# Attention over 64 steps: the last 16 steps written out on all engines, without the work for steps 64 and 65

## Chip, cores and metric

One core of one Trainium2 chip runs the whole program. The metric is the device time in microseconds; less is better. Measured three times, the kernel before takes 4761.25 us in the median (4761.22 to 4762.66).

## What is computed

Two transformer layers over one sequence of 4096 tokens with 256 features, each with an attention and a feed-forward part. The change touches the attention of the first layer only, which in the reference is

```python
q = _split_heads(x @ Wq.T + bq)          # 16 heads of 16 features
k = _split_heads(x @ Wk.T + bk)
v = _split_heads(x @ Wv.T + bv)
scores = jnp.einsum('hbnd,hbmd->hbnm', k, q) * SCALE
attn = jax.nn.softmax(scores, axis=-1)
out = jnp.einsum('hbnm,hbmd->hbnd', attn, v)
```

So for each of 4096 rows of k there are scores with 4096 columns of q; a softmax over the columns; and the weighted sum of v. What follows (projection, a routed and a shared feed-forward part, a linear attention with gates, a mixture of 64 experts) is not changed.

## The kernel before

The program is a sequence of phases with a barrier of all engines between them: setup, q/k/v of layer 0, the attention phase, and the later stages. Each phase has one instruction stream per engine, ordered by hand; the engines are tied by semaphores that count up. A wait for a count that depends on a loop's variable is worked out by register instructions on the engine that waits.

**Steps.** The attention phase takes the heads in pairs (HPAIRS = 8, the heads of a pair on two halves of the partitions, index e) and the 4096 rows of k in blocks of 512 (NB = 8). A step is one pair and one block: STEPS = 64. A step takes the 4096 columns of q in MC = 32 chunks of 128.

**Two passes of scores.** The softmax wants the maximum of each row ahead of its exps. So the scores are made twice. `units_a` (line 798, matmuls L795) makes scores for a later step into PSUM tile A, with rows of k on the partitions; VectorE's `unit_max` (L908) takes the maximum of each 1024-wide piece into PM, and `block_max` (L915) the negated maximum of the block. GpSimd splits that into parts (`shift_parts`, L939 to L951) and SyncE copies them as extra rows under the keys (`load_shift`, L750, L756). Then `unit_s` (L808) and `unit_fine` (L816, bf16) make the scores once more into the three banks of SB, turned, with the maximum already taken off by those rows. ScalarE takes the exp (L885) into PR. `values` (L828) multiplies PR with VH (v and a column block of ones) and adds up in PV. At a step's end ScalarE copies PV to OS (L896) and GpSimd stores it (L967) as NUM and DEN.

**Order on TensorE.** `step(two, hp, nb)` runs q = 2, 4, ... 32; I call one such pass a turn, 16 of them make a step. A turn issues, in this order: one A pair, two S matmuls (both heads), the third S, the second A pair, 8 values matmuls, 4 fine matmuls, 8 values matmuls. The A pairs run ahead: in the turns q = 2 to 20 they are units 12 to 31 of step t + 1, and in q = 22 to 32 units 0 to 11 of step t + 2 (LEAD = 10). The S matmuls of q = 32 are already the first of step t + 1. ScalarE's `step` likewise does the exps 4 to 63 of step t and then 0 to 3 of step t + 1.

**Loops.** `in_steps` (L711) runs TensorE and ScalarE: a hardware loop of HPAIRS // 2 = 4 rounds of two head pairs, 16 steps each. Since every step looks ahead, in the last round A is made for steps 64 and 65, and S and four exps for step 64, which do not exist; nobody uses them. VectorE has its own loop over two blocks (L922), and after it the maxima of step 64 and 12 units of step 65. SyncE and GpSimd already have a loop of three rounds and the last 16 steps written out behind it (L777, L979). SyncE in `step` loads the keys for step t + 3 (`load_k`, 18 transfers, L727 and L732), at nb = 0 the queries of the next pair (`load_q`), then the shift rows of step t + 1, and in the last 16 steps behind that copies of weights for the later stages (L786).

Of the kernel before, what the change touches and what calls it, by code (L numbers as in the profile page):

```python
# [25 lines left out]
NB = T // TB  # L26
# [567 lines left out]
MC = T // P  # L594
HPAIRS = HEADS // 2
STEPS = HPAIRS * NB
# [10 lines left out]
LEAD = 10  # L607
# [58 lines left out]
def attention_phase(nc, d, K, V_all):  # L666
# [5 lines left out]
    with ExitStack() as ctx:  # L672
# [35 lines left out]

        def in_steps(eng, body):

            with eng.Fori(0, HPAIRS // 2) as two:  # L711
                for hp in range(2):
                    for nb in range(NB):
                        body(two, hp, nb)

        def number(two, hp, nb):
            return two * (2 * NB) + (hp * NB + nb)
# [2 lines left out]
        with nc.Block() as block:  # L720
            @block.sync
            def _(sp):
                def load_stack(dst, name, parts, pair, cols, signal):
                    for e in range(2):
                        for r, j in enumerate(parts):
                            at = e * HALF + r * HD
                            sp.dma_start(dst[at:at + HD, :].bitcast(F32),  # L727
                                         d[name][j, bass.ds(pair * HD + e * P, HD), cols]).then_inc(signal, 16)

                def load_fine(dst, name, parts, pair, cols, signal):  # L730
                    for r, j in enumerate(parts):
                        sp.dma_start(dst[r * HD:(r + 1) * HD, :],  # L732
                                     d[name][j, bass.ds(pair * HD, HD), cols]).then_inc(signal, 16)

                def load_k(pair, nb):
                    cols, ready = slice(nb * TB, (nb + 1) * TB), k_loaded[nb % K_SLOTS]
                    load_stack(KA[:, nb % K_SLOTS, :], "KAD", K_PARTS, pair, cols, ready)
                    load_stack(KST[:, nb % K_SLOTS, :], "KS", K_PARTS, pair, cols, ready)
                    load_fine(KF[:, nb % K_SLOTS, :], "KFD", FINE_K, pair, cols, ready)

                def load_q(pair, slot):
                    load_stack(QST[:, slot, :], "QS", Q_PARTS, pair, slice(0, T), q_loaded[slot])
                    load_fine(QF[:, slot, :], "QFD", FINE_Q, pair, slice(0, T // 2), q_loaded[slot])

                def load_shift(b, nb):
                    sp.wait_ge(neg_low, count(b + 1))
                    for e in range(2):
                        for j in range(PARTS):
                            row = e * HALF + STACK + j
                            sp.dma_start(KST[row:row + 1, nb % K_SLOTS, :].bitcast(F32),  # L750
                                         NM[:, nb % 2, j, e * TT:(e + 1) * TT].bitcast(F32),
                                         allow_slow_non_contiguous=True).then_inc(shift_loaded[nb % 2], 16)
                    sp.wait_ge(neg_fine, count((b + 1) * FINE))
                    for j in range(FINE):
                        row = FINE_STACK + j
                        sp.dma_start(KF[row:row + 1, nb % K_SLOTS, :], NF[:, nb % 2, j, :], allow_slow_non_contiguous=True  # L756
                                     ).then_inc(shift_loaded[nb % 2], 16)

                def step(t, pair, hp, nb, following):
                    sp.wait_ge(s_done, count(t * EXPS))  # L760
                    alone(sp, passed)
                    if nb + 3 < NB:
                        load_k(pair, nb + 3)
                    else:
                        load_k(following, nb + 3 - NB)
                    if nb == 0:
                        load_q(following, 1 - hp)
                    load_shift(t + 1, (nb + 1) % NB)

                load_k(0, 0)  # L770
                sp.wait_ge(rows_set, count(2))
                load_q(0, 0)
                load_k(0, 1)
                load_k(0, 2)
                load_shift(0, 0)
                sp.wait_ge(rows_set, count(4))
                with sp.Fori(0, HPAIRS // 2 - 1) as two:  # L777
                    for hp in range(2):
                        for nb in range(NB):
                            step(number(two, hp, nb), two * 2 + hp, hp, nb, two * 2 + (hp + 1))  # L780
                for hp in range(2):
                    pair = HPAIRS - 2 + hp
                    for nb in range(NB):
                        step(pair * NB + nb, pair, hp, nb, (pair + 1) % HPAIRS)
                        for dst, src in early[hp * NB + nb::2 * NB]:
                            sp.dma_start(dst, src, allow_slow_non_contiguous=True).then_inc(ahead_moved, 16)  # L786
                sp.wait_ge(ahead_moved, count(16 * len(early)))

            @block.tensor
            def _(pe):  # L790
# [42 lines left out]
                def step(two, hp, nb):  # L833
                    t = number(two, hp, nb)
                    for q in range(2, MC + 2, 2):
                        ahead, u = divmod(q + LEAD, MC)
                        ahead += 1
                        past, a_nb = divmod(nb + ahead, NB)
                        a_slot = 1 - hp if past else hp
                        if u == 0:  # L840
                            block = hp * NB + nb + ahead
                            pe.wait_ge(k_loaded[a_nb % K_SLOTS], count((two * 4 + (block // K_SLOTS + 1)) * K_LOAD))
                            if a_nb == 0:
                                pe.wait_ge(q_loaded[1 - hp], count((two + (hp + 1) // 2 + 1) * Q_LOAD))
                        s_t, s_nb, s_slot = t, nb, hp
                        if q >= MC:
                            s_t, s_nb, s_slot = t + 1, (nb + 1) % NB, 1 - hp if nb == NB - 1 else hp
                        if q == MC:
                            block = hp * NB + nb + 1
                            pe.wait_ge(shift_loaded[s_nb % 2], count((two * 8 + (block // 2 + 1)) * SHIFT))  # L850
                        units_a(t + ahead, u, a_nb, a_slot)
                        unit_s(s_t, q % MC, 0, s_nb, s_slot)
                        unit_s(s_t, q % MC, 1, s_nb, s_slot)
                        unit_s(s_t, q % MC + 1, 0, s_nb, s_slot)
                        units_a(t + ahead, u + 1, a_nb, a_slot)
                        if q == 2 and nb == 0:
                            pe.wait_ge(vh_ready, count(two * 4 + (hp * 2 + 2)))
                        values(t, q - 2, hp)
                        unit_fine(s_t, q % MC + 1, s_nb, s_slot)
                        values(t, q - 1, hp)  # L860

                pe.wait_ge(rows_set, count(2))
# [16 lines left out]
            @block.scalar  # L879
            def _(act):  # L880
                def exp(t, v):
                    if v % 2 == 0:
                        act.wait_ge(p_free, count(t * MC + (v // 2 + 1)))
                    act.wait_ge(s_done, count(t * EXPS + (v + 1)))
                    nc.scalar.activation(PR[:, v % P_SLOTS, :], SB[:, s_bank(v), :], ACT.Exp,  # L885
                                         scale=SCALE).then_inc(s_free, 1)

                def step(two, hp, nb):
                    t = number(two, hp, nb)
                    for v in range(4, EXPS):  # L890
                        exp(t, v)
                    for v in range(4):
                        exp(t + 1, v)
                    act.wait_ge(p_free, count((t + 1) * MC + P_AHEAD))
                    act.wait_ge(os_free, count(t + 1))
                    nc.scalar.copy(OS[:, nb % 2, :], PV[:, 0:HB]).then_inc(pv_read, 1)  # L896

                act.sem_inc(s_free, S_BANKS)
                for v in range(4):
                    exp(0, v)  # L900
                in_steps(act, step)

            @block.vector
            def _(dve):
# [17 lines left out]
                with dve.Fori(0, STEPS // 2) as two:  # L922
                    for par in range(2):
                        block_max(two * 2 + par, par)
                block_max(STEPS, 0)
                for u in range(LEAD + 2):
                    unit_max(STEPS + 1, u, 1)

            @block.gpsimd
            def _(pool):  # L930
# [24 lines left out]
                def step(t, pair, hp, nb, next_pair):  # L955
                    if next_pair is not None:
                        pool.wait_ge(p_free, count(t * MC + P_AHEAD))
                        alone(pool, passed)
                        values_of(next_pair, 1 - hp)
                    shift_parts(t + 1, (nb + 1) % 2)  # L960
                    pool.wait_ge(pv_read, count(t + 1))
                    alone(pool, passed)
                    for e in range(2):
# [1214 lines left out]
```

## Time and profile before

| | us |
|---|---|
| median of 3 runs | 4761.25 |
| the profiled execution | 4765.43 |
| its span, first to last instruction | 4763.8 |
| PE matmul busy | 4494.4 |
| DVE busy | 3549.6 |
| ACT busy | 3149.2 |
| POOL busy | 543.8 |
| attention, from the first reduction of A to the last copy of PV | about 209 to 2757 |

PE is TensorE's matmul row, PEld its weight loads, DVE VectorE, ACT ScalarE, POOL GpSimd, SP SyncE. The rows below come from one profiled execution; times are from the start of its span. A row of a timeline merges instructions of one line that follow each other; in brackets behind it stands how long the engine was idle before and what ended that, and "issue" means nothing that the profile shows. A matmul's end is modelled, so the start times say more.

### The profile page before, as it was taken

To read this page: it belongs to the slowest core of one execution; us is meant where nothing else is said; L and a number is where in the kernel's file an instruction comes from. 1 tells how busy PE (TensorE), PEld (TensorE's weight loads), DVE (VectorE), ACT (ScalarE), POOL (GpSimd) and SP (SyncE) were. 2 spreads that over 40 slices of the span, in tenths; PEclk is the share of its full clock that TensorE was granted. 3 is DMA by queue.
4 is the path that set the end of the run, shared out by engine and by line. 5 is a ranking of instruction groups with operands and counts; after the bars stand their busy time and mean duration, and the time that the engine had idled before them with its cause. 6 is when DMAs were issued, how large, how long until landed. Compare 5 with 4: busy or idle time off the path is not lost. (4 is left out here: it accounts for less than half of the span.)

```text
span 4763.8 us, 109195 instructions
## 1 busy us (share of the span) xinstructions
PE 4494.4 (94%) x37027; PEld 2754.6 (58%) x37027; DVE 3549.6 (75%) x3659; ACT 3149.2 (66%) x5605; POOL 543.8 (11%) x1384
## 2 busy tenths in 40 slices
PE   6599999999999999999999969999886799999999
PEld 5344444444444444444444447777665688888887
DVE  4599999999999999999999955555344554444444
ACT  3168888888888888888888844444474454444444
POOL 4411111111111111111111100000000000000000
PEclk8789999999999999999999979999998899999999
DMA  5520200200202002013121220000001300000000
GB/s 194 177 33 18 33 19 18 35 18 18 35 19 34 18 20 37 19 23 75 40 57 37 45 99 27 27 27 18 27 18 62 112 14 14 9 13 13 13 9 10
DMA packets 217987, 182.45 MB, mean 38 GB/s; under 512 B 128032, under 2 KB 167632, under 8 KB 216448
## 3 DMA queue, kind: packets, MB, share of 16 engines
q1 hardware_dynamic: 201152, 167.99, 13.9%
q0 software_dynamic: 16384, 8.42, 0.7%
q8 instruction: 286, 4.69, 0.4%
q14 instruction: 165, 1.35, 0.1%
HBM read 120.47 MB, written 71.89 MB: 40 GB/s over the span
## 5 line engine op out<-in xcount | busy, mean ns | idle before, releaser
L908 DVE TENSOR_REDUCE PM<-A 128x2 f32<-128x1024 f32 x2092 | 2457.0, 1221 | 90.0 <-PE A L795 58.3
L885 ACT ACTIVATE PR<-SB 128x512 f32<-128x512 f32 x4100 | 2120.7, 603 | 360.9 <-PE SB L808 353.4
L828 PE MATMUL PV<-PR,VH 128*32 128x256 f32 x16384 | 1292.5, 387 | 0.0
L795 PE MATMUL A<-QST,KA 48*128 48x512 f32 x4184 | 1193.5, 476 | 66.2 <-DMA QF<-QFD 40.5
L828 PEld LDWEIGHTS PV<-PR,VH 128*32 128x32 f32 x16384 | 432.3, 110 | 553.5 <-issue 363.4
L795 PEld LDWEIGHTS A<-QST,KA 48*128 48x128 f32 x4184 | 426.6, 187 | 525.7 <-issue 453.5
L808 PE MATMUL SB<-KST,QST 50*128 50x512 f32 x3075 | 687.4, 410 | 4.5 <-issue 4.3
L808 PEld LDWEIGHTS SB<-KST,QST 50*128 50x128 f32 x3075 | 387.1, 187 | 211.5 <-ACT PR L885 202.7
L2068 DVE TENSOR_TENSOR m_h_lo<-m_h_full,m_h_hi 128x512 fp32r<-128x512 f32 x320 | 221.8, 693 | 276.4 <-ACT m_h_hi L1968 276.2
L816 PE MATMUL SB<-KF,QF 99*32 99x512 bf16 x4100 | 414.6, 384 | 1.2 <-ACT PR L885 1.2
L1962 ACT ACTIVATE m_h_full<-m_h,constants 128x512 f32<-128x512 f32 x320 | 219.7, 687 | 275.4 <-PE m_h L69 274.4
L1968 ACT CAST m_h_hi<-m_h_full 128x512 fp32r<-128x512 f32 x320 | 198.6, 621 | 226.7 <-DVE m_h_full L2065 224.6
L2065 DVE TENSOR_TENSOR m_h_full<-m_h_full,m_c 128x512 f32<-128x512 f32 x256 | 175.6, 686 | 231.0 <-ACT m_h_full L1962 224.5
L1264 DVE SCALAR_TENSOR_TENSOR chosen<-gate_out,h_ps 128x512 f32<-128x512 f32 x128 | 88.1, 688 | 194.5 <-PE h_ps L69 194.5
L1203 ACT ACTIVATE h_full<-chosen,constants 128x512 f32<-128x512 f32 x128 | 92.7, 724 | 205.8 <-DVE chosen L1264 205.6
L967 POOL DMA_DIRECT2D NUM<-OS x256 | 126.6, 495 | 862.5 <-ACT OS L896 796.4
L67 PE MATMUL m_h<-ln_hi,moe_w_hi 128*128 128x512 f32 x512 | 207.5, 405 | 0.0
L68 PE MATMUL m_h<-ln_lo,moe_w_hi 128*128 128x512 f32 x512 | 202.5, 395 | 0.0
L69 PE MATMUL m_h<-ln_hi,moe_w_lo 128*128 128x512 f32 x512 | 202.0, 394 | 0.0
L68 PE MATMUL m_y<-m_h_lo,moe_w_hi 128*128 128x512 f32 x512 | 201.9, 394 | 0.0
L67 PE MATMUL m_y<-m_h_hi,moe_w_hi 128*128 128x512 f32 x512 | 201.1, 393 | 0.2 <-DVE m_h_lo L2068 0.2
L69 PE MATMUL m_y<-m_h_hi,moe_w_lo 128*128 128x512 f32 x512 | 199.6, 390 | 0.0
(295 smaller groups left out, 5412.2 us busy)
## 6 DMA issues: line engine op xcount, KB each, us to landing
QST<-QS SPq DMA_DIRECT2D x54, 256.0 KB, 9.2
KA<-KAD SPq DMA_DIRECT2D x402, 32.0 KB, 1.8
KST<-KS SPq DMA_DIRECT2D x402, 32.0 KB, 1.9
QS<-parts SPq DMA_DIRECT2D x16, 512.0 KB, 5.5
KS<-parts SPq DMA_DIRECT2D x16, 512.0 KB, 5.9
KAD<-dealt SPq DMA_DIRECT2D x16, 512.0 KB, 4.8
m_x<-X3T SPq DMA_DIRECT2D x16, 512.0 KB, 4.1
moe_w_lo<-W SPq DMA_DIRECT2D x16, 512.0 KB, 9.9
```

The costliest lines, as they stand in the source:

```text
L67: nc.tensor.matmul(out, w[0], x[0], start=first, stop=False)
L68: nc.tensor.matmul(out, w[0], x[1], start=False, stop=False)
L69: return nc.tensor.matmul(out, w[1], x[0], start=False, stop=last)
L795: return nc.tensor.matmul(A[:, u % 2 * 2 + e, :], keys, QST[rows, slot, j * TB:(j + 1) * TB], start=True, stop=True)
L808: nc.tensor.matmul(SB[:, s_bank(v), :], QST[rows, slot, c * P:(c + 1) * P], KST[rows, nb % K_SLOTS, :], start=True, stop=True).then_inc(s_ ...
L816: mm = nc.tensor.matmul(SB[r * 2 * HD:(r + 1) * 2 * HD, s_bank(v), :], QF[0:FINE_ROWS, slot, at:at + 2 * HD], KF[0:FINE_ROWS, nb % K_SLOTS ...
L828: mm = nc.tensor.matmul(PV[at:at + 2 * HD, 0:HB], VH[:, slot, e, c, :], PR[:, (2 * c + e) % P_SLOTS, b * HB:(b + 1) * HB], start=(c == 0), ...
L885: nc.scalar.activation(PR[:, v % P_SLOTS, :], SB[:, s_bank(v), :], ACT.Exp, scale=SCALE).then_inc(s_free, 1)
L908: nc.vector.tensor_reduce(PM[:, par, :, i, j:j + 1], A[:, u % 2 * 2:u % 2 * 2 + 2, :], AX.X, ALU.max).then_inc(a_free, 1)
L1962: nc.scalar.activation(h_full[:, c % RING, :], h_ps[:, c % 2, :], ACT.Silu, bias=bias).then_inc(full_ready, 1)
L1968: nc.scalar.copy(h[0][:, c % RING, :], h_full[:, c % RING, :]).then_inc(hi_ready, 1)
L2068: nc.vector.tensor_tensor(h[1][:, c % RING, :], h_full[:, c % RING, :], h[0][:, c % RING, :].bitcast(F32), ALU.subtract).then_inc(lo_ready, 1)
```

## The change

`in_steps` gets three rounds, and the steps of the last round follow it with numbers that are constants. A new `exists(t)` is true for a loop's value and for a constant below 64; where it is false, TensorE leaves out the A pairs, S and fine matmuls, ScalarE the four exps, GpSimd the shift parts, and SyncE the loads of keys, queries and shift rows. VectorE's tail behind its loop goes. TensorE's stream leaves out 88 A matmuls, 3 S and 4 fine matmuls with their weight loads.

```diff
--- before.py
+++ after.py
@@ -708,10 +708,17 @@
 
         def in_steps(eng, body):
 
-            with eng.Fori(0, HPAIRS // 2) as two:
+            with eng.Fori(0, HPAIRS // 2 - 1) as two:
                 for hp in range(2):
                     for nb in range(NB):
                         body(two, hp, nb)
+            for hp in range(2):
+                for nb in range(NB):
+                    body(HPAIRS // 2 - 1, hp, nb)
+
+        def exists(t):
+
+            return not isinstance(t, int) or t < STEPS
 
         def number(two, hp, nb):
             return two * (2 * NB) + (hp * NB + nb)
@@ -761,11 +768,12 @@
                     alone(sp, passed)
                     if nb + 3 < NB:
                         load_k(pair, nb + 3)
-                    else:
+                    elif exists(t + 3):
                         load_k(following, nb + 3 - NB)
-                    if nb == 0:
+                    if nb == 0 and exists(t + NB):
                         load_q(following, 1 - hp)
-                    load_shift(t + 1, (nb + 1) % NB)
+                    if exists(t + 1):
+                        load_shift(t + 1, (nb + 1) % NB)
 
                 load_k(0, 0)
                 sp.wait_ge(rows_set, count(2))
@@ -837,7 +845,7 @@
                         ahead += 1
                         past, a_nb = divmod(nb + ahead, NB)
                         a_slot = 1 - hp if past else hp
-                        if u == 0:
+                        if u == 0 and exists(t + ahead):
                             block = hp * NB + nb + ahead
                             pe.wait_ge(k_loaded[a_nb % K_SLOTS], count((two * 4 + (block // K_SLOTS + 1)) * K_LOAD))
                             if a_nb == 0:
@@ -845,18 +853,22 @@
                         s_t, s_nb, s_slot = t, nb, hp
                         if q >= MC:
                             s_t, s_nb, s_slot = t + 1, (nb + 1) % NB, 1 - hp if nb == NB - 1 else hp
-                        if q == MC:
+                        if q == MC and exists(s_t):
                             block = hp * NB + nb + 1
                             pe.wait_ge(shift_loaded[s_nb % 2], count((two * 8 + (block // 2 + 1)) * SHIFT))
-                        units_a(t + ahead, u, a_nb, a_slot)
-                        unit_s(s_t, q % MC, 0, s_nb, s_slot)
-                        unit_s(s_t, q % MC, 1, s_nb, s_slot)
-                        unit_s(s_t, q % MC + 1, 0, s_nb, s_slot)
-                        units_a(t + ahead, u + 1, a_nb, a_slot)
+                        if exists(t + ahead):
+                            units_a(t + ahead, u, a_nb, a_slot)
+                        if exists(s_t):
+                            unit_s(s_t, q % MC, 0, s_nb, s_slot)
+                            unit_s(s_t, q % MC, 1, s_nb, s_slot)
+                            unit_s(s_t, q % MC + 1, 0, s_nb, s_slot)
+                        if exists(t + ahead):
+                            units_a(t + ahead, u + 1, a_nb, a_slot)
                         if q == 2 and nb == 0:
                             pe.wait_ge(vh_ready, count(two * 4 + (hp * 2 + 2)))
                         values(t, q - 2, hp)
-                        unit_fine(s_t, q % MC + 1, s_nb, s_slot)
+                        if exists(s_t):
+                            unit_fine(s_t, q % MC + 1, s_nb, s_slot)
                         values(t, q - 1, hp)
 
                 pe.wait_ge(rows_set, count(2))
@@ -889,7 +901,7 @@
                     t = number(two, hp, nb)
                     for v in range(4, EXPS):
                         exp(t, v)
-                    for v in range(4):
+                    for v in range(4 if exists(t + 1) else 0):
                         exp(t + 1, v)
                     act.wait_ge(p_free, count((t + 1) * MC + P_AHEAD))
                     act.wait_ge(os_free, count(t + 1))
@@ -922,9 +934,6 @@
                 with dve.Fori(0, STEPS // 2) as two:
                     for par in range(2):
                         block_max(two * 2 + par, par)
-                block_max(STEPS, 0)
-                for u in range(LEAD + 2):
-                    unit_max(STEPS + 1, u, 1)
 
             @block.gpsimd
             def _(pool):
@@ -957,7 +966,8 @@
                         pool.wait_ge(p_free, count(t * MC + P_AHEAD))
                         alone(pool, passed)
                         values_of(next_pair, 1 - hp)
-                    shift_parts(t + 1, (nb + 1) % 2)
+                    if exists(t + 1):
+                        shift_parts(t + 1, (nb + 1) % 2)
                     pool.wait_ge(pv_read, count(t + 1))
                     alone(pool, passed)
                     for e in range(2):
```

## Rows read from the trace of the kernel before

**Rows 1.** The page, part 2: the span in 40 equal slices

```profile
PE   6599999999999999999999969999886799999999
...
PEclk8789999999999999999999979999998899999999
```

**Rows 2.** Groups by line, 2600 to 2756: busy us, mean ns, idle before and releaser

```profile
L908 DVE TENSOR_REDUCE PM<-A 128x2 f32<-128x1024 f32 x131 | 153.9, 1221 | 2.8 <-PE A L795 1.0 <-issue 0.3
L885 ACT ACTIVATE PR<-SB 128x512 f32<-128x512 f32 x261 | 134.9, 603 | 20.9 <-PE SB L808 20.8
```

**Rows 3.** Timeline, 2749.4 to 2755: start, length, engine, line, operation, tiles, count

```profile
2749.43 0.50 PE L795 MATMUL A<-QST,KA 48*128 48x512 f32 x2
...
2749.76 0.69 PE L808 MATMUL SB<-KST,QST 50*128 50x512 f32 x3
...
2750.20 2.06 ACT L885 ACTIVATE PR<-SB 128x512 f32<-128x512 f32 x4 [0.30 <-PE SB L808]
...
2751.84 0.50 PE L795 MATMUL A<-QST,KA 48*128 48x512 f32 x2
...
2752.31 0.18 PEld L808 LDWEIGHTS SB<-KST,QST 50*128 50x128 f32 x1 [0.18 <-ACT PR L885]
...
2753.43 0.40 PE L816 MATMUL SB<-KF,QF 99*32 99x512 bf16 x4
...
2754.19 0.50 PE L795 MATMUL A<-QST,KA 48*128 48x512 f32 x2
...
2754.53 0.69 PE L808 MATMUL SB<-KST,QST 50*128 50x512 f32 x3
...
2754.96 0.60 ACT L885 ACTIVATE PR<-SB 128x512 f32<-128x512 f32 x1 [0.29 <-PE SB L808]
```

**Rows 4.** Timeline of ACT around the third jump back

```profile
2054.29 0.41 ACT L896 COPY OS<-PV 128x256 f32<-128x256 f32 x1
...
2092.99 0.41 ACT L896 COPY OS<-PV 128x256 f32<-128x256 f32 x1
...
2131.39 0.41 ACT L896 COPY OS<-PV 128x256 f32<-128x256 f32 x1
...
2179.13 0.41 ACT L896 COPY OS<-PV 128x256 f32<-128x256 f32 x1
```

**Rows 5.** The instructions of the loop's line 711

```profile
L711 PEldq COMPARE_BRANCH  x4: 83/3508/3697, 880.9 to 2755.8; - x4
...
L711 ACTq COMPARE_BRANCH  x4: 40/45/50, 882.0 to 2756.9; - x4
```

**Rows 6.** Timeline after the third jump back, 2132 to 2158

```profile
2133.90 0.50 PE L795 MATMUL A<-QST,KA 48*128 48x512 f32 x2 [2.75 <-issue]
...
2156.98 0.72 PE L808 MATMUL SB<-KST,QST 50*128 50x512 f32 x3 [2.02 <-issue]
```

**Rows 7.** Windows (busy us by engine, clock ahead of the last two); PE's timeline, 1514 to 1519

```profile
2159.00:2165.00 6.00, 6.00 (x39) 2.75 (x33) 3.00 (x5) 2.76 (x6) 1.09 (x6) 0.50 0.00 0
...
2820.00:2840.00 20.00, 18.59 (x80) 14.51 (x79) 17.16 (x18) 13.31 (x20) 0.00 (x0) 1.00 0.00 1
...
1514.19 0.79 PE L795 MATMUL A<-QST,KA 48*128 48x512 f32 x2
...
1518.49 0.79 PE L795 MATMUL A<-QST,KA 48*128 48x512 f32 x2
```

**Rows 8.** Timeline of POOL after its second jump back and its loop's exit

```profile
1519.77 0.61 POOL L933 COPY VH<-V_all 128x512 f32 x1 [6.91 <-issue]
...
2139.13 1.16 POOL L933 COPY VH<-V_all 128x512 f32<-128x512 f32 x2 [2.00 <-DMA DEN<-OS]
```

**Rows 9.** Timeline, the last two copies

```profile
2718.51 0.41 ACT L896 COPY OS<-PV 128x256 f32<-128x256 f32 x1
...
2756.88 0.41 ACT L896 COPY OS<-PV 128x256 f32<-128x256 f32 x1
```

**Rows 10.** Timeline of SP's queue, the last shift rows of a step

```profile
2746.60 1.89 SPq L756 DMA_DIRECT2D KF<-NF  x3
```

## The prediction, made before the change was measured

> **What bounds the kernel now.** I read the slices first, to find the stretches by their limits. The attention is slices 3 to 23: PE is full there, and the granted clock is full but for single slices [rows 1]. The change touches only this part, in its last quarter. The chain of waits of the page is made of the later stages and says nothing here, so I went to the groups of an undisturbed stretch of 156 us: DVE's reductions were idle 2.8 us, ACT's exps 20.9 us, nearly all of it waiting for PE's S matmuls [rows 2]. So PE's in-order stream sets the pace.
>
> Next the timeline of single turns (a turn is one pass of PE's q loop, two query chunks; 16 make a step, 64 steps the attention) [rows 3]. From one first A pair to the next PE takes 2.41 us (2749.43 to 2751.84) and then 2.35 (to 2754.19), so 4.76 us for two. ACT's four exps take 2.06 us of a turn, and PE's third S had its weights held 0.18 us by an exp, so a loop through ACT lies beside PE's own order.
>
> Then the steps, by ACT's copy that ends each [rows 4]: 38.70, 38.40, then 47.74. Undisturbed steps take 38.4 and 38.7 in turn; the one of 47.74 holds the third jump back of the loop over 16 steps. Its excess over 38.7 is 9.04 us. The last question is what makes it. The list of one source line shows that PE's four branches at the loop's end took 83 ns at least, 3508 in the median and 3697 at most, the last at 2755.8 [rows 5]. Three of them jump back and one leaves. PE stands 2.75 us at 2133.90 without a releaser, then 2.02 us more at 2156.98 [rows 6], and after the second stall the clock is granted at 0.50 for 6 us [rows 7]. DVE and ACT wait for PE there.
>
> **The change, part by part.**
>
> (1) The loops of PE and ACT run three times instead of four, and the last 16 steps follow as straight code. The two jumps that stay (near 881 and 1506) keep their price. The third becomes a loop's exit. What does an exit cost? The trace has one of the same loop: the minimum of 83 ns [rows 5]; since the median of four is 3508 ns, the jumps back are the three long ones. A second witness is POOL, whose loop was already written out for the last two pairs: its copies of V after its second jump back stood 6.91 us without a releaser, and at the third place, where it falls out of its loop, they waited only for a DMA (2.00 us) [rows 8]. So I take the whole excess as gone, second stall and slow clock included: 47.74 - 38.70 = 9.0 us. If only the first stall went, it would be its 2.75 us [rows 6]; that is the lower bound of this term. ACT's own branch took at most 50 ns [rows 5] and adds nothing.
>
> A page has another price for this, and it makes a rival below. The Trainium skill, page "Advanced Engine Details and Errata", section "Control Flow Timing", gives about 108 ns for a compare-and-branch. By that, one jump saved would be worth 0.1 us and not 9.
>
> (2) The A matmuls of steps 64 and 65 are left out: in step 62 the units of the last 6 turns (q from 22), in step 63 all of its 16 turns, with DVE's 44 reductions and one small one. DVE was not ahead of PE, so its 44 x 1.22 us [rows 2] are no gain in themselves. What counts is PE's order. From the first A pair to the S pair it takes 0.33 us; a weight load lasts 0.18, and I estimate that 0.10 of it stays uncovered and would then show ahead of S instead, so an A pair costs 0.23 us, and both 0.47 of a turn [rows 3]. PE alone would then go at 2.35 - 0.47 = 1.88 us. It can't, because of the loop through ACT [rows 3]: exps start 2750.20, end 2752.26; only then the third S of the next turn loads its weights (2752.31); the S pair of the turn after that starts 2754.53; the next exps start 2754.96. That closes after 4.76 us for two turns, which is the measured pace. This round passes the second A pair of one turn and the first of the next, so two of the four A pairs of its two turns, and falls to 4.76 - 0.47 = 4.29, or 2.15 us a turn. Before, a turn of these steps took 38.4 / 16 = 2.40 us [rows 4, 9]. For 21 turns (6 + 15): 21 x 0.25 = 5.2 us.
> Bounds: ACT without any wait does an exp in about 0.49 us (2.06 for four less the last one's 0.60, by three), 1.95 us a turn, so at most 21 x 0.45 = 9.5 us; at the other end nothing (the pace is held by something that I don't see). I take the value of the loop, because the same loop gives the pace of before to 0.01 us.
>
> (3) The last turn (q = 32 of step 63). Its S pair, third S, fine matmul and four exps belong to step 64 and go. Before, from the fine matmul at 2753.43 to the copy at 2756.88 it was 3.45 us [rows 3, 9]. After: the exp of that fine result starts 0.6 later, takes 0.6, the last values 0.1 + 0.22 + 0.38, the copy 0.2 behind: 2.1 us. Gain 1.3.
>
> (4) Waits with constants. In the written-out steps register instructions on PE and ACT fall away. No row shows that an exp or a matmul waited for one: the four exps of a turn take 2.06 us, about 0.49 from one to the next [rows 3]. I set it at 0. It can't be over 2.40 - 2.35 = 0.05 us a turn, the distance to PE's faster turn, for 234 turns: under 12 us; a third of it, 4 us, goes into the range, since the faster turn is every second one already.
>
> (5) SP and POOL. SP drops the key loads of steps 64 to 66, the query load at step 56 and the shift rows of step 64; POOL drops its seven small instructions for step 64. All of it lies beside PE. SP's queue is only relieved: in step 63 the weight copies that stood behind the shift rows now issue some 30 to 45 us sooner, so nothing of them is late at the end. What remains must still come in time: step 63's shift rows. Their cover, read from the same rows one step on: the last is issued by 2748.49, and S would use them at 2754.53 [rows 3, 10]; with some 2 us for landing there are 4 us to spare; with six turns shortened by 0.25 it is 2.5. Cost 0. If that cover were gone it would cost its lateness, under 1 us.
>
> (6) The end. After the last copy, at 2756.88 [rows 9], come POOL's eight stores and the barrier of all engines. That stretch waits for the copy and for nothing that is left out, so it keeps its length and only moves.
>
> Sum: 9.0 + 5.2 + 1.3 = 15.5 us. The profiled execution took 4765.43 us (its span 4763.8), so it would take 4749.9; it lies 4.2 above the median of the runs. From the median 4761.25: **4745.8 us**, 0.33% less.
>
> **Rivals.**
> - *The edge stays* (0.10). The pages of straight code may have to be fetched at the same place as well. For: the stall has no releaser in the trace, and the second one comes 23 us after the first, so it isn't the branch instruction itself. Against: the exit of 83 ns, POOL's third place [rows 5, 8]. Only (2) and (3) remain: 6.5 us, 4754.7. The page's 108 ns of the sentence above comes out the same way, 4754.7 or a tenth less; rows 5 speak against it for PE and for it for DVE and ACT.
> - *The pace doesn't improve without A* (0.13). A wait that takes the place of A's time, as the third S already waits 0.2 us for its exp [rows 3]. Then 9.0 + 1.3 = 10.3, 4751.0, just beyond the 0.2% bound.
> - *More than the loop says* (0.15). ACT reaches 1.95 us a turn (9.5 instead of 5.2) or the register instructions mattered (up to 4): 18 to 24 us, 4737 to 4743.
> - *Slower: the clock falls in the A-free turns* (0.03). PE gets small idle times in every turn. A turn at half clock takes 4.29 us (A pair at 1514.19 to A pair at 1518.49 [rows 7]), 2.14 more than 2.15. If it starts with the first A-free turn, 21 x 2.14 = 45 us against 15.5 gained: 4791. Slower than before from 8 such turns on. For: little; the clock fell only after stalls of 2 us and more [rows 6, 7]. Against: PE busy 18.59 of 20 us at 1.00 in another stage [rows 7]. The Trainium skill, page "TensorE: Matmul & The Clock Gate", section "A second HAM failure mode: psum-queue depth-cycling", says that small idle times between groups of matmuls, from cycling through PSUM banks, can make the clock fall and rise; by it this rival would be the likeliest. No stretch of this trace at full clock bears it out, though three banks of S are cycled all the time.
> - *The gain is eaten behind the attention* (0.04): clock or transfers of the next stage fall worse. 4754 to 4762.
>
> **How the numbers follow.** Forecast 0.55, rivals as above. The measurement of this kernel can tell about 0.2% (9.5 us, 4751.7) from no change. Faster by more: 0.55 + 0.15 + half of 0.13 = 0.77. Within: the other half, the edge that stays, and most of the last rival, 0.19. Slower: 0.04. The range leaves out the slow clock and the far end of the gains: 4738 (15.5 + 4.3 + 4) to 4755 (the edge stays).
>
> **What would show it.** PE's branch list with two long ones and one short near 2130; no stall of PE near 2133 and 2157 and the clock full there; that step 38.7 long. Turns of 2.15 us after A's last matmul, ACT idle about 0.1 us a turn. The copy that ends the attention near 2741.4, and everything behind it as far from it as before. Wrong would be: a stall near 2131 in the written-out code; turns of 2.4; a clock of 0.50 in the last 50 us; a later stage longer than before.

## The result and the profile after

The changed kernel takes 4755.66 us in the median of 20 runs, the kernel before 4763.37 in 20 runs of the same comparison. The ratio is 0.9984, 95% interval 0.9978 to 0.9991: 7.7 us less, where 15.5 had been forecast. Two of the 20 runs of the kernel before took 7268 and 7158 us, and no trace of them is kept; without them its median is 4762.89 and the difference 7.2 us. The profiled execution of the changed kernel took 4759.58 us.

The page of the changed kernel, its span and busy times:

```profile
span 4757.9 us, 106285 instructions
...
PE 4492.3 (94%) x36932; PEld 2746.2 (58%) x36932; DVE 3497.0 (73%) x3614; ACT 3146.4 (66%) x5601; POOL 542.3 (11%) x1377
```

DVE lost the 53 us of reductions that were left out, and the span 5.9 us. The clock's digits on the page are those of [rows 1].

The loop's line in the changed kernel, the branches of PE (minimum, median, maximum in ns):

```profile
L711 PEldq COMPARE_BRANCH  x3: 82/3337/3806, 881.8 to 2133.3; - x3
```

There are three now, where [rows 5] had four: two long and one of 82 ns, the last, at 2133.3. The copies that end the steps (ACT's timeline; start, length), first around the place of the old third jump, then the last three:

```profile
2134.33 0.41 ACT L908 COPY OS<-PV 128x256 f32<-128x256 f32 x1
...
2173.40 0.41 ACT L908 COPY OS<-PV 128x256 f32<-128x256 f32 x1
...
2212.23 0.41 ACT L908 COPY OS<-PV 128x256 f32<-128x256 f32 x1
...
2679.67 0.41 ACT L908 COPY OS<-PV 128x256 f32<-128x256 f32 x1
...
2717.14 0.41 ACT L908 COPY OS<-PV 128x256 f32<-128x256 f32 x1
...
2751.31 0.37 ACT L908 COPY OS<-PV 128x256 f32<-128x256 f32 x1 [0.76 <-PE PV L836]
```

In place of the 47.74 us of [rows 4] the step after 2134.33 takes 39.07, so the jump's cost is gone. But it doesn't take 38.70, and the next takes 38.83 and not 38.4. The step with six A-free turns takes 37.47 us, the last one 34.17, and both were 38.4 before. So both gains are there, and something new of 0.3 to 0.4 us in every written-out step. The windows say what it isn't (busy us by engine, then granted clock, share of DMA and GB/s):

```profile
2133.00:2153.00 20.00, 20.00 (x228) 9.32 (x225) 19.35 (x18) 17.24 (x36) 5.07 (x10) 1.00 0.74 109
...
2720.00:2740.00 20.00, 20.00 (x213) 8.65 (x216) 0.00 (x0) 18.54 (x37) 2.00 (x5) 1.00 0.06 8
```

PE is full at a clock of 1.00 right behind the old jump (and in 2153 to 2173, where the second stall was, as well), and DVE is idle in the last window while the clock stays at 1.00. The timeline of a turn in step 51 (start, length, engine, line) against [rows 3]:

```profile
2270.88 0.66 PE L816 MATMUL SB<-KST,QST 50*128 50x512 f32 x3
...
2271.37 2.06 ACT L897 ACTIVATE PR<-SB 128x512 f32<-128x512 f32 x4 [0.38 <-PE SB L816]
```

From the S pair to the first exp it is 0.49 us (2270.88 to 2271.37), and so in the median of 165 turns of the written-out steps. In [rows 3] it was 0.44 and 0.43. This is a piece of the round through ACT that the prediction had used for the pace, and it is passed once in two turns: 8 x 0.055 = 0.4 us a step. What stands there on ACT is a new instruction. The list of the line that waits for the scores (L896, `act.wait_ge(s_done, ...)`), whole, and then for 2271 to 2271.5 alone:

```profile
L896 ACTq EVENT_SEMAPHORE  x512: 17/17/17, 258.4 to 2748.8; - x171
...
L896 ACTq EVENT_SEMAPHORE  x1: 17/17/17, 2271.3 to 2271.3; - x1
```

There are 512 of them, one for each exp whose two waits both have constants: the even exps of the written-out steps (30 in the first of them, whose exps 0 to 3 still belong to the loop, 32 in each of the 15 others) and two ahead of the loop. The one at 2271.3 ends just before the exp at 2271.37. The kernel before had only the two ahead of its loop, and inside the loop a register instruction on that line, which ran long before its exp (here at 2200.3, for the exp at 2201.33):

```profile
L884 ACTq EVENT_SEMAPHORE  x2: 17/17/17, 257.4 to 257.8; - x2
...
L884 ACTq ALU_OP  x1: 35/35/35, 2200.3 to 2200.3; - x1
```

I read it so: in the loop the first wait of such an exp (p_free, a PR slot that has long been free) rides on a register instruction and the exp itself carries the second, s_done. With constants there is no register instruction; the exp carries the first, and the second, the late one, has an instruction of its own ahead of it. ACT starts on the exp only when that is through. The Trainium skill, page "Perfetto Trace Analysis", section "Identifying Dependency Chains", says that an instruction waiting on several engines may have EventSemaphore instructions put ahead of it; the 512 rows agree. Its section "Per-instruction lifecycle: what the profiler-reported window actually captures" has the sequencer take up the next instruction only after one that it handles alone; that would explain a later start. The size of it, about 0.06 us, is from the runs here.

### The profile page after: what moved, and what is told of

Its sections match the earlier page's. It is cut to its first block and busy times, and to the rows that moved or that the text cites. A ratio compares the mean times of both kernels' runs of the same rounds, so it can differ in the third digit from the quotient of the medians.

```text
span 4757.9 us, 106285 instructions
## 1 busy us (share of the span) xinstructions
PE 4492.3 (94%) x36932; PEld 2746.2 (58%) x36932; DVE 3497.0 (73%) x3614; ACT 3146.4 (66%) x5601; POOL 542.3 (11%) x1377
## 5 line engine op out<-in xcount | busy, mean ns | idle before, releaser
L920 DVE TENSOR_REDUCE PM<-A 128x2 f32<-128x1024 f32 x2048 | 2404.9, 1220 | 89.2 <-PE A L803 50.9
L897 ACT ACTIVATE PR<-SB 128x512 f32<-128x512 f32 x4096 | 2117.8, 603 | 356.3 <-PE SB L816 349.2
L803 PE MATMUL A<-QST,KA 48*128 48x512 f32 x4096 | 1178.0, 474 | 63.3 <-DMA QF<-QFD 41.1
L816 PE MATMUL SB<-KST,QST 50*128 50x512 f32 x3072 | 702.2, 415 | 2.0 <-issue 1.5
```

Source lines behind the costliest of these rows:

```text
L803: return nc.tensor.matmul(A[:, u % 2 * 2 + e, :], keys, QST[rows, slot, j * TB:(j + 1) * TB], start=True, stop=True)
L816: nc.tensor.matmul(SB[:, s_bank(v), :], QST[rows, slot, c * P:(c + 1) * P], KST[rows, nb % K_SLOTS, :], start=True, stop=True).then_inc(s_ ...
L920: nc.vector.tensor_reduce(PM[:, par, :, i, j:j + 1], A[:, u % 2 * 2:u % 2 * 2 + 2, :], AX.X, ALU.max).then_inc(a_free, 1)
```

## The experiments

Two theories. *Order of waits*: the written-out steps are dearer because the wait that ends last stands ahead of the exp. *Straight code*: they are dearer because they are written out, whatever the order (their instructions come later, or TensorE's waits with constants cost).

**1. The changed kernel, s_done as the first wait where numbers are constants.**

```diff
 def exp(t, v):
+    if isinstance(t, int):
+        act.wait_ge(s_done, count(t * EXPS + (v + 1)))
     if v % 2 == 0:
         act.wait_ge(p_free, count(t * MC + (v // 2 + 1)))
-    act.wait_ge(s_done, count(t * EXPS + (v + 1)))
+    if not isinstance(t, int):
+        act.wait_ge(s_done, count(t * EXPS + (v + 1)))
```

> The changed kernel, with one edit: where an exp has two waits and its numbers are constants, the wait for the scores (s_done) is written first and the one for the free PR slot (p_free) second. Theory (order of waits): in the written-out steps the wait that ends last, s_done, sits on an instruction of its own ahead of the exp, and the exp's start comes 0.07 us later after its S matmul (0.49 instead of 0.42 us in the traces); with the order changed the exp itself carries it. Then the written-out steps take 38.4 and 38.7 us again (38.85 and 39.07 in the changed kernel), two A-free turns 4.30 us (4.37), and the kernel gains about 6 us on the changed one: ratio to before 0.997, about -14 us. Rival (straight code is slower in itself: instruction supply, or TensorE's waits with constants): nothing moves, 38.85 and 39.07, ratio 0.998.

Measured 4746.3 us, ratio to before 0.9964 (0.9951 to 0.9978). Its timeline in step 51, and the line that now has the extra instructions (L897, p_free), whole and for 2270 to 2271:

```profile
2270.29 0.64 PE L816 MATMUL SB<-KST,QST 50*128 50x512 f32 x3
...
2270.72 2.06 ACT L900 ACTIVATE PR<-SB 128x512 f32<-128x512 f32 x4 [0.34 <-PE SB L816]
```

```profile
L897 ACTq EVENT_SEMAPHORE  x512: 17/17/17, 180.7 to 2733.2; - x171
...
L897 ACTq EVENT_SEMAPHORE  x1: 17/17/17, 2270.8 to 2270.8; - x1
```

There are as many extra instructions, but the one at 2270.8 runs when the exp of 2270.72 has already started, and so belongs to a later one. The pair to exp is back at 0.43 us. The copies (around the old jump, then the last three):

```profile
2125.62 0.40 ACT L911 COPY OS<-PV 128x256 f32<-128x256 f32 x1
...
2164.34 0.40 ACT L911 COPY OS<-PV 128x256 f32<-128x256 f32 x1
...
2665.28 0.40 ACT L911 COPY OS<-PV 128x256 f32<-128x256 f32 x1
...
2702.30 0.40 ACT L911 COPY OS<-PV 128x256 f32<-128x256 f32 x1
...
2735.95 0.37 ACT L911 COPY OS<-PV 128x256 f32<-128x256 f32 x1 [0.76 <-PE PV L836]
```

The step of the old jump takes 38.72 us, the last two 37.02 and 33.65. The order of waits holds, straight code falls. For this kernel the forecast's sum of 15.5 us less agrees with what was measured, 16.1 (interval 10.5 to 23).

**2. The kernel before, loops kept, waits turned round.** Every exp waits for s_done first, then p_free.

> The kernel before, loops as they were, only the order of the two waits of an exp turned round (s_done first, p_free second). Theory (order of waits): in the loop the first wait is put on a register instruction and the exp carries the second, so now the late wait is the one that stands ahead; every step pays what the written-out ones pay, 0.41 us, 64 x 0.41 = 26 us: ratio 1.0055, exps start 0.49 us after their S pair. Rival (straight code is slower in itself): there is no straight code here, ratio 1.000.

Measured 4792.55 us, ratio 1.006 (1.0044 to 1.0075): 30 us slower without a line of straight code. Timeline of one turn, and the register instruction of the p_free line (L884) there:

```profile
2269.75 0.77 PE L808 MATMUL SB<-KST,QST 50*128 50x512 f32 x3
...
2270.25 2.06 ACT L885 ACTIVATE PR<-SB 128x512 f32<-128x512 f32 x4 [0.28 <-PE SB L808]
...
L884 ACTq ALU_OP  x1: 35/35/35, 2270.2 to 2270.2; - x1
```

S pair to exp is 0.50 us. The register instruction, which in the kernel before ran about a microsecond ahead of the exp, now stands right before it (2270.2 and 2270.25), as one that has waited for the scores would. The steps take 39.0 and 39.2 us, so the price is a little above the written-out one.

**3 and 4. Written out, nothing left out, with either order of waits.** Both have the kernel before's code with this edit; the second has the exp of experiment 1 as well.

```diff
-with eng.Fori(0, HPAIRS // 2) as two:
+with eng.Fori(0, HPAIRS // 2 - 1) as two:
     for hp in range(2):
         for nb in range(NB):
             body(two, hp, nb)
+for hp in range(2):
+    for nb in range(NB):
+        body(HPAIRS // 2 - 1, hp, nb)
```

> The kernel before with the last 16 steps of TensorE and ScalarE written out and nothing left out: A, S and exps of steps 64 and 65 stay, VectorE's tail too. Both theories: the third jump back is gone (-7 to -10 us), 16 steps cost 0.41 more each (+6.5): -2 us, ratio 0.9996, within 0.2% of before. What the changed kernel has beyond this is the left-out work: 5 to 6 us. If the left-out work were worth nothing, this would be as fast as the changed kernel, 0.9984.

> As e3_out_only, with s_done as the first wait of the written-out exps as in s1_order. This is the jump back alone. Theory (order of waits): -7 to -10 us, ratio 0.9981, steps of 38.4 and 38.7 throughout, the step of the old third jump 38.7. Rival (straight code slower in itself): -2 us as e3_out_only. The difference to s1_order is the left-out work alone: 6 us.

Measured 4759.95 us, 0.9994 (0.9985 to 1.0003), and 4753.15 us, 0.9978 (0.9969 to 0.9987). Copies of the first, then of the second (the one ahead of the old jump, the next, the last):

```profile
2133.47 0.40 ACT L899 COPY OS<-PV 128x256 f32<-128x256 f32 x1
...
2172.57 0.40 ACT L899 COPY OS<-PV 128x256 f32<-128x256 f32 x1
...
2756.89 0.40 ACT L899 COPY OS<-PV 128x256 f32<-128x256 f32 x1
```

```profile
2127.84 0.41 ACT L902 COPY OS<-PV 128x256 f32<-128x256 f32 x1
...
2166.56 0.41 ACT L902 COPY OS<-PV 128x256 f32<-128x256 f32 x1
...
2744.55 0.41 ACT L902 COPY OS<-PV 128x256 f32<-128x256 f32 x1
```

The stretch from the copy ahead of the old third jump to the last copy holds all that the change does and nothing else, and neither of the two other jumps. It is 625.49 us in the kernel before [rows 4, 9] and 616.98 in the changed one; 623.42 in the third kernel, 616.71 in the fourth, 610.33 in the first. So the jump alone is worth 616.71 - 625.49 = -8.8 (by the medians of experiment 4, 9.3), the left-out work 610.33 - 616.71 = -6.4, the order of waits +6.7 (from 616.71 to 623.42, or from 610.33 to 616.98). Sum -8.5; the medians say -7.7. The -8.8 rests on one traced jump, the step of 47.74 us.

**5. The wait for the slot moved to the odd exps**, where scores come early.

```diff
+    if isinstance(t, int):
+        if v % 2 == 1:
+            act.wait_ge(p_free, count(t * MC + ((v + 1) // 2 + 1)))
-    if v % 2 == 0:
+    elif v % 2 == 0:
         act.wait_ge(p_free, count(t * MC + (v // 2 + 1)))
+    if isinstance(t, int) and t == STEPS - 2 * NB and v == 4:
+        act.wait_ge(p_free, count(t * MC + (v // 2 + 1)))
     act.wait_ge(s_done, count(t * EXPS + (v + 1)))
```

> The changed kernel, with the wait for the free PR slot moved, in the written-out steps, from the even exp that needs it to the odd exp ahead of it (p_free first, s_done second, as in the changed kernel). As many exps as before have two waits and an extra instruction, but the first exp of a turn, whose scores come last, has one wait again. If the extra instruction costs only where the wait behind it ends last on the chain (order of waits, theory): as s1_order, 4746 us, ratio 0.9965, 0.42 us from S pair to exp, written-out steps 38.4 and 38.7. If the extra instructions cost by their number (rival): as the changed kernel, 0.998, steps 38.85 and 39.07.

The last added condition stands for the first written-out exp, whose predecessor is still in the loop. Measured 4748.18 us, 0.9969 (0.9957 to 0.9981). One turn:

```profile
2270.83 0.65 PE L816 MATMUL SB<-KST,QST 50*128 50x512 f32 x3
...
2271.26 2.06 ACT L902 ACTIVATE PR<-SB 128x512 f32<-128x512 f32 x4 [0.32 <-PE SB L816]
```

0.43 us again, with 513 extra instructions on the s_done line. Their number is no cost that shows here; what counts is that none stands between the last-coming scores and their exp.

**6. All 64 steps written out** on TensorE and ScalarE (`for two in range(HPAIRS // 2)` in place of the loop), order of waits and left-out work as in experiment 1.

> All 64 steps of TensorE and ScalarE written out, order of waits and left-out work as in s1_order; the loops of VectorE, SyncE and GpSimd stay. Theory (each jump back of TensorE costs 7 to 10 us, in two stalls and slow clock, and straight code costs nothing once the late wait is on the exp): two more jumps gone, 16 to 18 us less than s1_order: about 4729 us, ratio 0.9930, no step over 38.8. Rival (straight code that long is fetched more slowly than a loop's, or the stalls are of the place and not of the jump): stalls stay near 885 and 1510, 4746 us, ratio 0.9965.

Measured 4729.25 us, 0.9927 (0.9914 to 0.9941). The step of the old first jump and its window:

```profile
876.00 0.40 ACT L908 COPY OS<-PV 128x256 f32<-128x256 f32 x1
...
914.72 0.40 ACT L908 COPY OS<-PV 128x256 f32<-128x256 f32 x1
...
876.00:915.00 39.00, 38.94 (x436) 18.31 (x434) 38.06 (x35) 33.70 (x67) 6.40 (x17) 1.00 0.45 69
```

38.72 us and full clock, where the kernel before has its first jump. By the ratios two more jumps are worth 17.6 us against experiment 1. The five runs of this kernel lie between 4725.5 and 4729.9 us.

**7 and 8. One engine's last steps written out alone**, nothing left out, waits in the old order.

> The kernel before, only TensorE's last 16 steps written out; ScalarE keeps its loop of four rounds, and nothing is left out. Theory (the third jump back costs on TensorE, the dearer exps are ScalarE's): the jump's 7 to 10 us gone, no step dearer, S pair to exp 0.42 us: about 4753.5, ratio 0.998, like e5_out_order. Rival (ScalarE's jump stalls as well and TensorE's only covers it): the step at 2131 stays over 40 us and the gain is under 5 us. Rival (TensorE's constants cost): steps of 38.8 in the last 16.

> The kernel before, only ScalarE's last 16 steps written out (p_free first, s_done second, as in the changed kernel); TensorE keeps its loop of four rounds, and nothing is left out. Theory: TensorE's third stall stays, 47 us for that step, and 16 steps pay 0.41 us: +6.5 us, 4768.5, ratio 1.0014. Rival (the dear steps need TensorE's straight code): 1.000.

TensorE alone: 4761.07 us, 0.9995 (0.9986 to 1.0004), not the 4753.5 of my theory. The steps behind are 38.4 and 38.7, so TensorE's constants cost nothing, but the step of the jump takes 45.04 us. Timeline there, then the instructions of ScalarE's loop line and the clock:

```profile
2132.48 2.06 ACT L888 ACTIVATE PR<-SB 128x512 f32<-128x512 f32 x4 [2.28 <-PE PV L831]
...
2133.13 0.40 PE L819 MATMUL SB<-KF,QF 99*32 99x512 bf16 x4 [1.62 <-ACT PR L888]
...
2134.13 0.79 PE L798 MATMUL A<-QST,KA 48*128 48x512 f32 x2
...
2138.43 0.79 PE L798 MATMUL A<-QST,KA 48*128 48x512 f32 x2
...
L711 ACTq COMPARE_BRANCH  x1: 45/45/45, 2129.8 to 2129.8; - x1
L711 ACTq FUSED_REGOPS  x1: 59/59/59, 2132.3 to 2132.3; - x1
...
2134.00:2143.00 9.00, 9.00 (x60) 4.13 (x58) 4.91 (x4) 4.89 (x10) 2.26 (x5) 0.50 0.83 121
```

ACT's branch at 2129.8 lasts 45 ns, but its next instruction, a register instruction at the loop's head, comes only at 2132.3, and the next exps start at 2132.48, after 2.28 us idle. (The row puts that idle time down to PE's values matmuls; those of this turn had ended by 2131.5.) PE, which didn't jump, comes to stand behind it for 1.62 us at 2133.13, and from 2134 its turns take 4.30 us (A pair 2134.13 to A pair 2138.43), at a clock of 0.50. So ScalarE's jump stalls too; as long as both jump, TensorE's longer stall covers it, and the gain comes only when both are gone. The first rival of that expectation was right. In the same trace the two jumps that both engines make take 44.76 and 44.78 us. ScalarE alone: 4766.76 us, 1.0008 (0.9999 to 1.0017), less than the 6.5 us expected, but its interval reaches them; in its trace the jump's step takes 46.29 us and the written-out ones behind it 38.88 and 39.07 in turn, as in the changed kernel:

```profile
2128.12 0.40 ACT L899 COPY OS<-PV 128x256 f32<-128x256 f32 x1
...
2174.41 0.40 ACT L899 COPY OS<-PV 128x256 f32<-128x256 f32 x1
...
2213.29 0.40 ACT L899 COPY OS<-PV 128x256 f32<-128x256 f32 x1
```

The dear steps are ScalarE's.

**9. VectorE's loop written out as well** (`for b in range(STEPS): block_max(b, b % 2)`), on top of experiment 6.

> e6_full with VectorE's loop over two blocks written out as well. In every kernel so far one turn in 32 takes 2.73 instead of 2.38 us, where VectorE goes round its loop (its branch lasts 0.056 us, with register instructions around it). If that round of the loop is what holds TensorE there, 31 x 0.33 = 10 us more go: 4719 us, ratio 0.9907, all steps 38.4. If it is the block's end itself (the small reduction of the negated maximum), nothing changes, 4729.

Measured 4721.33 us, 0.9911 (0.9897 to 0.9924), 42.8 us less than before. A step that took 38.7:

```profile
2142.78 0.41 ACT L908 COPY OS<-PV 128x256 f32<-128x256 f32 x1
...
2181.19 0.41 ACT L908 COPY OS<-PV 128x256 f32<-128x256 f32 x1
```

38.41 us, and so do all steps between the first and the A-free ones. The steps of 38.4 stayed as they were, so it isn't VectorE's constants but the round of its loop that made every second step 0.3 us longer. The gain on experiment 6 is 7.9 us by the medians of two chips and 8.65 from the first to the last copy, where 10 had been expected.

**10 and 11. The changed kernel and the one of experiment 1 again, side by side.**

> The changed kernel itself, beside s1 again on one chip, for the size of what the order of waits costs. By the steps of the traces: 13 full written-out steps before the first A-free turn and 10 more turns, 0.41 us a step, 5.6 us, and 22 A-free turns at 0.035, 0.8 us: 6.4 us slower than c2_order.

> As s1_order (the changed kernel with the late wait on the exp). 6.4 us faster than c1_changed; ratio to before 0.9968. If the medians of two chips misled and the traces' steps are right, the difference is 6 to 7 us and not the 9.4 between the first two medians.

Measured 4756.35 us, 0.9985 (0.9976 to 0.9994), and 4747.4 us, 0.9968 (0.9958 to 0.9979). The difference is 9.0 us, not 6 to 7. The stretch of the traces gives 6.6 (617.07 and 610.43 us). The 2 us between are within the intervals; whether they are real stays open. Against the kernel before, beside which they ran, the two are 6.3 and 15.2 us faster.

## Why the prediction was wrong

- *(1) The jump* was right in what it is and near in size. Experiment 4 has it alone: 8.8 us by the traces, for 9.0 forecast. But both numbers contain the same 47.74 us, so they can't confirm each other; the medians, which can, say 9.3 (interval 6 to 15). In the traces kept there are 21 steps with a jump on both engines (experiment 2 left out); they took 46.3 us in the mean, 7.6 above 38.7. The forecast took one of the dearer ones, and that it fits so well is in part luck. The second stall and the slow clock went with the first. The rival in which the edge stays is out, although its number, 4754.7, is the nearest to the measured one: the time alone would have pointed to the wrong cause. The Trainium skill, page "Advanced Engine Details and Errata", section "Control Flow Timing", gives about 108 ns for a compare-and-branch; by an estimate from it the three jumps of experiment 6 would be worth 0.3 us. The traces disagree for this jump; only the exit's 82 ns is near it. One sentence of this step was wrong: that ScalarE's branch "adds nothing", read from its 50 ns. Experiment 7 shows that alone it keeps 6 us of the cost. The kernel before had it in the list behind [rows 5], where ScalarE's branch at 2131.4 is followed by its next register instruction only at 2133.9:

```profile
L711 ACTq COMPARE_BRANCH  x1: 45/45/45, 2131.4 to 2131.4; - x1
...
L711 ACTq FUSED_REGOPS  x1: 59/59/59, 2133.9 to 2133.9; - x1
```

It did no harm to the sum because the change writes out both engines. (DVE, for which the rival names [rows 5], has no row there; its own loop's branch takes 56 ns.)
- *(2) Without A.* The round through ACT gave 4.29 us for two turns. In experiment 1, where the exp carries the late wait as it did in the loop, it is 4.31 and then 4.30:

```profile
2719.68 0.82 PE L816 MATMUL SB<-KST,QST 50*128 50x512 f32 x3
...
2723.99 0.82 PE L816 MATMUL SB<-KST,QST 50*128 50x512 f32 x3
```

In the changed kernel it is 4.37, by the same later start:

```profile
2721.70 0.84 PE L816 MATMUL SB<-KST,QST 50*128 50x512 f32 x3
...
2726.07 0.85 PE L816 MATMUL SB<-KST,QST 50*128 50x512 f32 x3
...
2749.14 0.40 PE L824 MATMUL SB<-KF,QF 99*32 99x512 bf16 x4
```

What the prediction says of the limit is too simple, though. The [rows 2] have DVE's reductions busy for 153.9 of 156 us: an engine that is idle 2.8 us is nearly full, and not one with time to spare. The four reductions of two turns take 4 x 153.9 / 131 = 4.7 us, right below the 4.76 of the round through ACT. Where VectorE lost a little more, at its loop's round, TensorE lost it too (experiment 9).

- *(3) The last turn.* From the last fine matmul (2749.14, above) to the last copy (2751.31) it takes 2.17 us in the changed kernel, for 2.1 forecast. (2) and (3) together: 6.5 forecast, 6.4 measured.
- *(4) Waits with constants* is the step that failed. It asked whether register instructions had cost anything, found that no exp or matmul waited for one, set 0 and gave the term a lower end of 0 and an upper of 4 us of gain. It never asked what the exp's two waits turn into once the register instruction that carried one of them is gone. Measured: a loss of 6.7 us, on the very round from which (2) was worked out. No row that was read showed such an exp; the trace of before has two of them ahead of the loop (the two EVENT_SEMAPHORE of L884 above). Nothing excluded a loss, and the range should have gone below nothing here. With 0.055 us in two turns as a loss over 256 turns the high end would have been some 7 us higher. As it was, the measured median lies 0.7 above it. That distance says little, since the kernel before was 2.1 us slower in this comparison than the 4761.25 from which the forecast started; the gain, about half of the forecast, is the miss.
- *(5) and (6)* held: no wait on shift rows shows in the changed kernel, and from the last copy to the next stage's first transfer it takes 19.1 us (2751.31 to 2770.40), and took 19.2 before.
- *The rivals.* The pace without A did improve. The slower clock didn't come: 1.00 in the A-free windows, with three banks of S in turn. The Trainium skill, page "TensorE: Matmul & The Clock Gate", section "A second HAM failure mode: psum-queue depth-cycling", says that small idle times between matmul groups can make the clock swing; these windows show no swing. None of the rivals was the one that happened.

## What to carry to other kernels

When a loop was written out here, the waits changed their carrier along with their numbers: look at each instruction with two waits, and put the wait that ends last where the instruction itself carries it (here, with constants, first in the code; in the loop, last). A jump back over 16 steps cost 6 to 10 us here, and writing out one engine alone gave little while the other still jumped. A round through two engines, added up from start times, predicted the pace to 0.01 us a turn; the same sum should be asked what could make one of its pieces longer.

## What the runs showed that was not expected

- An exp with two constant waits starts about 0.06 us later when the late one is second (0.49 us after its S pair, for 0.43); in a loop with the order turned, 0.07 to 0.08.
- The step with a jump took between 44.61 us (experiment 3) and 48.69 (changed kernel) where 38.7 is the rule: 6 to 10 us. What the engines wait for behind the jump no trace shows. Without jumps on TensorE and ScalarE the five runs of a kernel lie within about 5 us of each other.
- A stall of 1.62 us on TensorE was followed by 9 us at a clock of 0.50 (experiment 7). Its two turns of 4.30 us cost some 3.8 us, more than the stall itself.
- VectorE's branch takes 0.056 us, but its loop's round, with reductions almost without a gap around it, cost the kernel 0.3 us each time, some 8 us in all.
